# One of three float32r products per weight tile issued as two matmuls of 256 columns

**Profiler page.** The page is one execution under the profiler, slowest core; times in us unless marked ns, Lnnn a source line. Parts: engine busy times, 40 slices in busy tenths (PEclk is TensorE's granted clock), DMA queues, the critical chain, the costliest instruction groups (busy, mean ns, idle before and its releaser), DMA issues.

```text
span 1507.7 us, 18911 instructions
## 1 busy us (share of the span) xinstructions
PE 1486.6 (99%) x6528; PEld 1229.3 (82%) x6528; DVE 733.7 (49%) x829; ACT 444.1 (29%) x576; POOL 157.8 (10%) x121
## 2 busy tenths in 40 slices
PE   7999999999999999999999999999999999999996
PEld 6888888888888888888888888888888888888884
DVE  6333454445544464444744446445464444644444
ACT  5222332223322242222422224222242222422221
POOL 0000001011011011010110110101101101111012
PEclk9999999999999999999999999999999999999997
DMA  7232553336433374333733337333373333733224
GB/s 268 98 98 83 196 156 113 111 112 221 143 117 119 111 224 142 119 117 104 247 127 110 111 122 256 112 111 111 119 246 113 123 111 146 214 119 123 99 76 145
DMA packets 57359, 210.96 MB, mean 140 GB/s; under 512 B 7168, under 2 KB 10240, under 8 KB 52736
## 3 DMA queue, kind: packets, MB, share of 16 engines
q1 hardware_dynamic: 57344, 210.79, 41.8%
HBM read 177.21 MB, written 33.55 MB: 140 GB/s over the span
## 4 chain that ended last, share of the span: by engine, by line
PE 98%; POOL 0%; DVE 0%; ACT 0%; SPq 0%; DMA 0%; POOLq 0%; issue 0%; ACTq 0%
PE wx L526 93%; PE bx L481 4%; PE ta L493 2%; POOL y L348 0%; DMA w_raw<-wT 0%; SPq L131 0%; DVE t_parts L353 0%; DVE y_lo L353 0%; POOLq L46 0%; PE ta L551 0%; DVE y L370 0%; DVE x_lo L353 0%; ACT y_hi L225 0%; ACT x_hi L225 0%; ACT t_parts L225 0%
## 5 line engine op out<-in xcount | busy, mean ns | idle before, releaser
L526 PE MATMUL wx<-x_hi,w_hi 128*128 128x512 f32 x2048 | 798.0, 390 | 7.8 <-DVE w_lo L353 7.8
L526 PE MATMUL wx<-x_lo,w_hi 128*128 128x512 f32 x2048 | 797.8, 390 | 0.0
L526 PE MATMUL wx<-x_hi,w_lo 128*128 128x512 f32 x2048 | 797.6, 389 | 0.0
L353 DVE TENSOR_TENSOR w_lo<-w_raw,w_hi 128x1024 fp32r<-128x1024 f32 (+1 forms) x268 | 362.0, 1351 | 441.8 <-ACT w_hi L225 441.6
L225 ACT ACTIVATE w_hi<-w_raw 128x1024 fp32r<-128x1024 f32 (+1 forms) x268 | 272.8, 1018 | 696.6 <-PE wx L526 695.5
L526 PEld LDWEIGHTS wx<-x_hi,w_hi 128*128 128x128 f32 x2048 | 385.1, 188 | 87.8 <-DVE x_lo L353 7.7
L526 PEld LDWEIGHTS wx<-x_hi,w_lo 128*128 128x128 f32 x2048 | 385.1, 188 | 80.1
L526 PEld LDWEIGHTS wx<-x_lo,w_hi 128*128 128x128 f32 x2048 | 385.1, 188 | 80.0
L328 POOL TENSOR_TENSOR y<-x_hi,x_lo (+1 forms) x112 | 151.3, 1374 | 1331.9 <-DVE out_sb L397 1331.9
L225 ACT ACTIVATE y_hi<-y 128x512 fp32r (+1 forms) x128 | 77.8, 633 | 330.1 <-DVE y L370 330.1
L370 DVE TENSOR_TENSOR y<-wx,y 128x512 f32 (+1 forms) x128 | 82.4, 685 | 139.6 <-PE wx L526 139.6
(11 more groups left out here) (22 smaller groups left out, 145.3 us busy)
## 6 DMA issues: line engine op xcount, KB each, us to landing
w_raw<-wT SPq DMA_DIRECT2D x252, 512.0 KB, 3.3
x_raw<-xT SPq DMA_DIRECT2D x28, 1024.0 KB, 5.4
outT<-out_sb SPq DMA_DIRECT2D x56, 512.0 KB, 2.6
a_raw<-aT SPq DMA_DIRECT2D x64, 128.0 KB, 6.6
y<-xT SPq DMA_DIRECT2D x16, 256.0 KB, 4.3
outT<-y SPq DMA_DIRECT2D x8, 512.0 KB, 3.8
w_raw<-wT SPq DMA_DIRECT2D x16, 128.0 KB, 4.7
b_raw<-bT SPq DMA_DIRECT2D x8, 128.0 KB, 7.6
```

The lines of the kernel that those rows point to most:

```text
L353: return nc.vector.tensor_tensor(out, a, b, SUB)
L526: last = nc.tensor.matmul(wx[u][t][:, :], w[c][:, own], x[:, cols], start=k == 0 and n == 0, stop=k == CHUNKS - 1 and n == 2)
```

**Starting point.**

| what | before |
|---|---|
| median of the runs | 1507.81 us |
| profiled execution, span | 1507.7 us |
| PE (matmul) busy | 1486.6 us, 99%, 6528 instructions |
| PEld (weight load) busy | 1229.3 us, 82%, 6528 instructions |
| DVE (VectorE) busy | 733.7 us, 49% |
| ACT (ScalarE) busy | 444.1 us, 29% |
| DMA | 210.96 MB, mean 140 GB/s |
| mean granted TensorE clock | 0.995 |

**Reference program.**

```python
# x: (8, 512, 2048) float32, ids: (8,), W: (8, 2048, 2048), A: (8, 2048, 16), B: (8, 16, 2048)
w = W[ids]                                   # one weight matrix per batch row
x = x + einsum('bsi,boi->bso', x, w)         # 8 times 512 x 2048 x 2048
Bx = einsum('bni,bri->bnr', x, B[ids])       # down to rank 16
x = x + einsum('bnr,bor->bno', Bx, A[ids])   # and up again, scaling 1.0
```

**Modification.** The third product of each weight tile, w_lo x_hi, is issued as two matmuls of 256 columns, one for each half of the tokens, into the two halves of the same PSUM bank. The first two products keep their 512 columns. Both halves name the same weights, and each matmul call has its weight load. The columns multiplied are the same; the 2048 w_lo matmuls become 4096, and the instructions of the whole kernel go from 6528 matmuls and 6528 loads to 8576 and 8576. The semaphore increment sits on the last half, as it sat on the last matmul.

```diff
--- before.py
+++ after.py
@@ -522,9 +522,14 @@
                         cols = slice(k * TOKENS, (k + 1) * TOKENS)
                         for t in range(2):
                             own = slice((kk * 2 + t) * P, (kk * 2 + t + 1) * P)
-                            for n, (w, x) in enumerate(((w_hi, x_hi), (w_hi, x_lo), (w_lo, x_hi))):
-                                last = nc.tensor.matmul(wx[u][t][:, :], w[c][:, own], x[:, cols],
-                                                        start=k == 0 and n == 0, stop=k == CHUNKS - 1 and n == 2)
+                            for n, x in enumerate((x_hi, x_lo)):
+                                nc.tensor.matmul(wx[u][t][:, :], w_hi[c][:, own], x[:, cols],
+                                                 start=k == 0 and n == 0, stop=False)
+                            for h in range(2):
+                                half = slice(h * TOKENS // 2, (h + 1) * TOKENS // 2)
+                                sent = slice(k * TOKENS + h * TOKENS // 2, k * TOKENS + (h + 1) * TOKENS // 2)
+                                last = nc.tensor.matmul(wx[u][t][:, half], w_lo[c][:, own], x_hi[:, sent],
+                                                        start=False, stop=k == CHUNKS - 1 and h == 1)
                     last.then_inc(blocks_done, 1)
 
             def row(b, prev):
```

**Outcome.** Change in run time: +2.2%.

The changed kernel took 1541.58 us (median of 2 runs, 1541.37 to 1541.79) against 1507.81 us: a ratio of 1.022, 95% interval 1.0203 to 1.0236, 33.8 us slower. The profiled execution has a span of 1540.0 us and took 1541.79 us itself; its mean granted TensorE clock is 0.996, against 0.995 before.

The account below looks back on a forecast made before the run. The prediction took TensorE, 98% of the chain, to bound the kernel. To 1508 us it added 2048 x 13.3 ns = 27 us for the added matmuls with loads, giving 1535 us; it forecast 1536 us, range 1515 to 1630.

Parts of the forecast that it names:

- the main term: On TensorE: 13.3 ns for each of 2048 added matmuls with their loads, 27 us in sum, giving 1535 us.
- the 13.3 ns went by columns: On TensorE: the 13.3 ns beyond 213.3 ns goes by columns, so nothing changes, 1508 us; no separate chance given.
- 2048 x 13.3 ns: On TensorE: the added matmuls with their loads cost 27 us in all, giving 1535 us.
- more than 2% slower: Whole kernel: chance 0.50, as the likeliest sum lay just under the 1538 us line and dearer rivals over it.
- dearer rivals: On TensorE: shared reading rate, 1601 us, or loads occupying their whole 0.19 us, 1815 us; no separate chances given.
- one reading rate shared by weights and columns: On TensorE: 640 columns in 227 ns, so each added load costs 45 ns, 93 us in all, 1601 us; no separate chance.
- loads that occupy their whole record: Pairs of halves: each load occupies 0.19 us, a pair 0.38 us, 307 us added, 1815 us; no separate chance.
- The load stays hidden behind 256 columns: At the halves: a load, 85 to 116 ns, is hidden or nearly behind 256 columns (107 ns) and their 13 ns.
- The estimate that scaled all of the 0.17 us: Weight load at the full clock: 85 ns if all of the 0.17 us seen at the lower clock scales.
- the one of 116 ns: Weight load at the full clock: 116 ns if only 128 weight columns scale with the clock.
- No other engine matters: Whole kernel: VectorE at 49% and ScalarE at 29% have slack, so only TensorE's own spacing counts.

**Why the prediction was nearly right, and which step missed.**

The forecast was 1536 us, with 1515 to 1630 as range; the kernel took 1541.6 us. The direction and the main term were right; the sum left out a second loss, and the cost was put in the wrong place. Below, a group is the three products of one weight tile: two long matmuls of 512 columns and the two halves of 256.

**The main cause: each added matmul with its load costs a fixed 13.3 ns of TensorE's time at 2.4 GHz.** The prediction read this from 227 ns for 512 columns, which are 213.3 ns at 2.4 GHz, and charged it 2048 times: 27 us. Shown: with all three products in halves, so with 6144 matmuls more and the same columns, the kernel took 1589.0 us against 1507.7 us, 13.2 ns for each added one, and a half stood at 120 ns. If the 13.3 ns went by columns, that kernel would have stayed near 1508 us. Charged 2048 times, this term is 27.3 of the measured 33.8 us. The Trainium skill says in "TensorE: Matmul & The Clock Gate", section "Wait — 56ns, not 53.3ns?", that back-to-back matmuls of N columns are exactly N / 1.2 GHz apart while cold and pay a fixed cost per matmul only at 2.4 GHz. The shape agrees with this trace: 512 columns and a pair of halves both take 427 ns at the 1.2 GHz of the first microseconds. The size differs: the page has about 2.5 ns, these matmuls, each with a load of float32r weights, pay 13.3 ns, and the measurement decides.

**The step that missed: "2048 x 13.3 ns" as the whole sum.** The change cost 33.8 us, 16.5 ns for each added matmul and not 13.3. The prediction also put all of it on the halves; by the start times the pair of halves grew by 3.8 ns and the two unchanged long matmuls by 5.9 and 6.4. The missing 3.2 ns a group, 6.5 us in all, is a second loss, by which the distances become uneven. That it goes by order and not by count is shown twice. With the two halves moved apart, same matmuls, loads and columns, the kernel took 1556.1 us, 14.5 us more than the change, so the loss does not need two short matmuls in a row either; with one of the two halves left out, so with as many matmuls as before, a group took 586.0 ns where columns and fixed costs make 573.3. Mixed lengths are not its only condition, though. The kernel before, all of whose matmuls have 512 columns, shows it too for the first nine starts after the clock rose:

```profile
14.02 0.40 PE L526 MATMUL wx<-x_hi,w_hi 128*128 128x512 f32 x1
14.25 0.40 PE L526 MATMUL wx<-x_lo,w_hi 128*128 128x512 f32 x1
14.49 0.39 PE L526 MATMUL wx<-x_hi,w_lo 128*128 128x512 f32 x1
14.71 0.39 PE L526 MATMUL wx<-x_hi,w_hi 128*128 128x512 f32 x1
14.94 0.40 PE L526 MATMUL wx<-x_lo,w_hi 128*128 128x512 f32 x1
```

By the start times these nine are 224 to 236 ns apart, 231.2 on average; from 15.9 us on, until the last one at 1485.6 us, every matmul follows at 226 or 227 ns. So an even stream settles at the fixed cost, and the mixed streams of these runs do so only in part or not at all. With loads of 64 instead of 128 weight columns an even stream did not settle either (about 689 ns for three products where 680 are the fixed cost). What inside TensorE makes a stream uneven was not found.

**The chance given to more than 2% slower came true for another reason.** The prediction gave it 0.50 because dearer rivals (one reading rate shared by weights and columns, 1601 us, or loads that occupy their whole record, 1815 us) lay over that line. Neither came true; the small second loss alone carried the time from 1535 us over the line at 1538 us, and that part of the forecast was luck.

**The load stays hidden behind 256 columns.** The prediction said so from the first two loads of the kernel, 0.17 us apart at the low clock, and estimated 85 to 116 ns at the full clock. Shown, and closer to the edge than it sounds: with the w_lo product in quarters of 128 columns loads started no closer than 108 to 112 ns apart and the kernel took 1988 us. A half at 112 to 120 ns is just long enough. The estimate that scaled all of the 0.17 us, 85 ns, was too low; the one of 116 ns was close. The 0.19 us of the load's record was rightly not taken for occupancy; by it the changed kernel would have been at 1815 us.

**The rival of one shared reading rate** for weights and moving columns (45 ns for an added load, 1601 us) is refuted by 13.2 ns for an added matmul and load. A weaker form, that the 13.3 ns is the time to read the weights' columns, fails too: with loads of 64 instead of 128 weight columns in two or in all of the three products the kernel took 1525.9 and 1526.0 us, longer than the 1507.7 and 1508.2 us beside it, where it would have come to 1482 and 1472 us; in neither did a narrow matmul stand closer than 224 ns to the next, where that form wants 220. Whether the fixed cost belongs to the load or to the matmul stays open: every matmul here has a load, and no run had one without.

**No other engine matters.** That too held: TensorE's three waits, 7.8, 2.9 and 2.2 us, are the same in both traces.

**What to carry to other kernels.**

Where TensorE is the whole chain, read the price of an instruction from the distance between starts, minus its columns at the clock: here 13.3 ns, which split matmuls pay once more each. Then check two things: whether the matmul with its fixed cost is still longer than the distance at which loads can follow one another (about 111 ns here: 256 columns with 120 ns are, 128 columns with 67 ns are not), and whether the stream stays even, since mixed lengths cost on average 3 to 13 ns a group more here, depending on their order. The cost of a change in such a stream may show up on instructions that it did not touch.

**What the runs showed that had not been expected.**

- The order of the same matmuls is worth 14.5 us, almost 1% (1541.6 against 1556.1 us).
- Weights of 64 instead of 128 columns, which also halve the output rows, made the stream slower by 18 us, although the load's own record fell from 188 to 134 ns.
- One kernel can switch between two stable rhythms of starts, as the kernel with its halves apart did, 693 to 694 ns and about 707 ns a group, with nothing that waits.
- The kernel before needed nine matmuls after the clock rose, 224 to 236 ns apart, before its starts settled at 226 to 227 ns.
